# Two-layer transformer kernel: the expert stage is computed with features on partitions

## The diff under test

The gate weights and the up weights now stand in the array, and 256 tokens move through at a time, so that the results have features on partitions and the transposes go. The routing share is then a number for each column, not for each partition. TensorE spreads it: a column of `wtok`, broadcast to 128x128, stands as weights and the identity moves through, which gives the share of each token on every partition. ScalarE copies that to `share`, and GpSimd multiplies it into the tokens (`xw`), which are what the up weights see; so the up product carries the share. VectorE multiplies silu and up product in one instruction for 256 tokens, straight into the operand of the down product (`hT`, now two buffers). The shares of an expert are spread one expert ahead (two experts ahead of the down product); those of the first two stand at the end of the previous turn. Ten of the memory settings that GpSimd makes at the start move behind the first batch's expert stage.

```diff
--- before.py
+++ after.py
@@ -160,9 +160,12 @@
     add("statistics1", ("expert_mul0", (0, 0)), ("expert_mul0", (0, 1)), "normalize1")
     for e in range(EXPERTS):
         for half in range(2):
+            if half == 0 and e < EXPERTS - 2:
+                add(("expert_share0", e + 2))
             if e < EXPERTS - 1:
                 add(("expert_in0", (e + 1, half)), ("expert_mul0", (e + 1, half)))
-            add((("expert_turn0", "expert_out0")[half], e))
+            if half:
+                add(("expert_out0", e))
             add(*[name for name, at in CHAIN if at == 2 * e + half])
             maxima0(max0_by_half[2 * e + half])
             maxima1(MAX1_BY_HALF[2 * e + half])
@@ -233,8 +236,9 @@
             add(("values0", s - 1))
         if kb in (1, 3):
             add(("weights0", s // 2))
-    add(("ffn_turn1", NB - 1), ("values0", 15), ("copy_out0", 3), ("ffn_out1", NB - 1), "result1",
-        ("turn_out0", 3), ("divide0", 3), "turn_heads0", "valuesn", "out0", ("expert_inn", (0, 0)), ("expert_inn", (0, 1)), "att0")
+    add(("ffn_turn1", NB - 1), ("values0", 15), ("copy_out0", 3), ("expert_sharen", 0), ("ffn_out1", NB - 1), "result1",
+        ("turn_out0", 3), ("divide0", 3), ("expert_sharen", 1), "turn_heads0", "valuesn", "out0", ("expert_inn", (0, 0)),
+        ("expert_inn", (0, 1)), "att0")
     return order
 
 
@@ -386,8 +390,9 @@
         wtok = sb("wtok", [P, NB, EXPERTS])
         wsec = sb("wsec", [P, NB, EXPERTS])
         sg = sb("sg", [P, NB, C])
-        hb = [sb(f"hb{n}", [P, NB, C]) for n in range(2)]
-        hT = sb("hT", [P, T])
+        share = [sb(f"share{n}", [P, T]) for n in range(2)]
+        xw = [sb(f"xw{n}", [P, T]) for n in range(2)]
+        hT = [sb(f"hT{n}", [P, T]) for n in range(2)]
 
 
         x1 = sb("x1", [P, NB, C])
@@ -421,8 +426,8 @@
 
 
         hf_last = wgu[:, :, :].rearrange("p e f -> p (e f)")[:, 0:NB * FF].rearrange("p (t f) -> p t f", t=NB)
-        hb_flat = [h[:, :, :].rearrange("p t c -> p (t c)") for h in hb]
-        ffn_rooms = {False: (xn[1], hf, (qval, qmag)), True: (xs, hf_last, hb_flat)}
+        sgT = sg[:, :, :].rearrange("p t c -> p (t c)")
+        ffn_rooms = {False: (xn[1], hf, (qval, qmag)), True: (xs, hf_last, hT)}
 
 
         dq = [nc.dram_tensor(f"dq{n}", [SPLITS, C, T], BF16).ap() for n in range(2)]
@@ -494,8 +499,9 @@
         gu_psum = sig("gu_psum", 2 * EXPERTS)
         silu_done = sig("silu_done", 2 * EXPERTS)
         h_ready = sig("h_ready", 2 * EXPERTS)
-        hT_psum = sig("hT_psum", EXPERTS)
-        hT_ready = sig("hT_ready", EXPERTS)
+        share_psum = sig("share_psum", EXPERTS)
+        share_copied = sig("share_copied", EXPERTS)
+        xw_ready = sig("xw_ready", EXPERTS)
         expert_done = sig("expert_done", EXPERTS)
         moe_added = sig("moe_added", 1)
         x1_ready = sig("x1_ready", 1)
@@ -546,6 +552,10 @@
 
             return scores[1] if e == 0 else gu_ps
 
+        def token_half(half):
+
+            return slice(2 * P * half, 2 * P * half + 2 * P)
+
         def half_probs(n):
 
             n %= 2 * RING
@@ -761,27 +771,34 @@
                         pe.wait_ge(o_normed[0], at(o_normed[0], previous, 4))
                     else:
                         pe.wait_ge(onT_ready[0], at(onT_ready[0], previous, 1))
-                for t in (2 * half, 2 * half + 1):
-                    last = nc.tensor.matmul(gu_bank(e)[:, 256 * t:256 * t + 256], xnT[:, blk(t)], wgu[:, e, :],
+                bank = gu_bank(e)[:, 512 * half:512 * half + 512]
+                nc.tensor.matmul(bank[:, 0:256], wgu[:, e, 0:C], xnT[:, token_half(half)], start=True, stop=True)
+                pe.wait_ge(xw_ready, at(xw_ready, b, e + 1))
+                nc.tensor.matmul(bank[:, 256:512], wgu[:, e, C:2 * C], xw[e % 2][:, token_half(half)],
+                                 start=True, stop=True).then_inc(gu_psum, 1)
+
+            def expert_share(b, previous, e):
+
+                if e:
+                    pe.wait_ge(share_copied, at(share_copied, b, e))
+                else:
+                    pe.wait_ge(weights_ready, at(weights_ready, b, 1))
+                    if previous is not None:
+                        pe.wait_ge(o_copied[0], at(o_copied[0], previous, 4))
+                for t in range(NB):
+                    last = nc.tensor.matmul(o_ps[:, blk(t)], wtok[:, t, e:e + 1].broadcast_to([P, P]), cf("ident32"),
                                             start=True, stop=True)
-                last.then_inc(gu_psum, 1)
-
-            def expert_turn(b, e):
+                last.then_inc(share_psum, 1)
+
+            def expert_out(b, previous, e):
                 pe.wait_ge(h_ready, at(h_ready, b, 2 * e + 2))
-                if e:
-                    pe.wait_ge(hT_ready, at(hT_ready, b, e))
-                transposes([o_ps[:, blk(t)] for t in range(NB)], [hb[e % 2][:, t, :] for t in range(NB)],
-                           cf("ident32"), hT_psum)
-
-            def expert_out(b, previous, e):
-                pe.wait_ge(hT_ready, at(hT_ready, b, e + 1))
                 if e == 0 and previous is not None:
                     pe.wait_ge(x1_ready, at(x1_ready, previous, 1))
                 elif e == 0:
                     pe.wait_ge(logits_ready, at(logits_ready, b, 1))
                 for t in range(NB):
 
-                    last = nc.tensor.matmul(y_ps[:, blk(t)], hT[:, blk(t)], wdown0[:, e, :], start=(e == 0 and t == 0),
+                    last = nc.tensor.matmul(y_ps[:, blk(t)], hT[e % 2][:, blk(t)], wdown0[:, e, :], start=(e == 0 and t == 0),
                                             stop=(e == EXPERTS - 1 and t == NB - 1), skip_group_check=True)
                 last.then_inc(expert_done, 1)
 
@@ -1105,8 +1122,10 @@
                         expert_in(b, previous, *k)
                     elif name == "expert_inn":
                         expert_in(b, i, *k)
-                    elif name == "expert_turn0":
-                        expert_turn(b, k)
+                    elif name == "expert_share0":
+                        expert_share(b, previous, k)
+                    elif name == "expert_sharen":
+                        expert_share(b, i, k)
                     elif name == "expert_out0":
                         expert_out(b, previous, k)
                     elif name == "score0":
@@ -1181,6 +1200,8 @@
             pe.wait_ge(wqk_ready, 1)
             project_in0(0, None)
             values_in0(0, None)
+            expert_share(0, None, 0)
+            expert_share(0, None, 1)
             pe.wait_ge(two_experts_loaded, 16 * N_EXPERTS[0])
             expert_in(0, None, 0, 0)
             expert_in(0, None, 0, 1)
@@ -1335,11 +1356,10 @@
             def expert_product(b, e, half):
                 dve.wait_ge(silu_done, at(silu_done, b, 2 * e + half + 1))
                 if e >= 2:
-                    dve.wait_ge(hT_psum, at(hT_psum, b, e - 1))
-                for t in (2 * half, 2 * half + 1):
-                    last = nc.vector.scalar_tensor_tensor(hb[e % 2][:, t, :], sg[:, t, :], wtok[:, t, e:e + 1],
-                                                          gu_bank(e)[:, 256 * t + C:256 * t + 256], ALU.mult, ALU.mult)
-                last.then_inc(h_ready, 1)
+                    dve.wait_ge(expert_done, at(expert_done, b, e - 1))
+                tokens = token_half(half)
+                nc.vector.tensor_tensor(hT[e % 2][:, tokens], sgT[:, tokens],
+                                        gu_bank(e)[:, 512 * half + 256:512 * half + 512], ALU.mult).then_inc(h_ready, 1)
 
             def maxima0(b, first, n):
                 qb, heads = MAX_TILES0[n]
@@ -1613,15 +1633,14 @@
                 act.wait_ge(gu_psum, at(gu_psum, b, 2 * e + half + 1))
                 if e:
                     act.wait_ge(h_ready, at(h_ready, b, 2 * e - 1 + half))
-                two = slice(2 * half, 2 * half + 2)
-                nc.scalar.activation(sg[:, two, :], gu_bank(e)[:, :].rearrange("p (t w) -> p t w", t=NB)[:, two, 0:C],
+                nc.scalar.activation(sgT[:, token_half(half)], gu_bank(e)[:, 512 * half:512 * half + 256],
                                      ACT.Silu).then_inc(silu_done, 1)
 
-            def expert_copy(b, e):
-                act.wait_ge(hT_psum, at(hT_psum, b, e + 1))
-                if e:
-                    act.wait_ge(expert_done, at(expert_done, b, e))
-                copy(hT[:, :], o_ps[:, :], hT_ready)
+            def expert_share(b, e):
+                act.wait_ge(share_psum, at(share_psum, b, e + 1))
+                if e >= 2:
+                    act.wait_ge(xw_ready, at(xw_ready, b, e - 1))
+                copy(share[e % 2][:, :], o_ps[:, :], share_copied)
 
             def exponentials0(b, n):
                 s, heads = EXP_TILES0[n]
@@ -1701,8 +1720,8 @@
                         values_in0(b)
                     elif name in ("expert_in0", "expert_inn"):
                         expert_silu(b, *k)
```

(24 more changed lines are left out.)

## The program it belongs to

```python
xn = _layernorm(x)                                   # x: (4, 512, 128) f32
logits = xn @ router_w + router_b                    # (tokens, 8)
topk_weights, topk_indices = lax.top_k(logits, k=2)
topk_weights = softmax(topk_weights)
# for each token and each of its two experts e:
h = silu(xn @ we_gate[e]) * (xn @ we_up[e])          # we_*: (8, 128, 128) f32
y += topk_weight * (h @ we_down[e])
x = x + attention0(xn) + y
# layer 1: attention over the 64 best keys, and an FP4-quantized feed-forward part
```

## The kernel as it stood

| what | value |
|---|---|
| median of 3 runs | 674.92 us (670.79 to 680.91) |
| time of the profiled execution | 676.58 us |
| its span | 674.8 us |
| mean granted TensorE clock | 0.924 of full speed |
| TensorE matmul busy | 554.8 us (82%), 4469 instructions |
| VectorE busy | 473.0 us (70%), 1180 instructions |
| ScalarE busy | 257.8 us (38%), 476 instructions |
| GpSimd busy | 116.6 us (17%), 214 instructions |

### One profiled run, no edit

How to read it: one execution, slowest core, us unless ns; L and a number is a source line. 1 busy time by engine, 2 the same in 40 slices (tenths; PEclk the granted TensorE clock), 3 DMA queues, 4 the chain that set the end, 5 groups by cost and what they waited for, 6 DMA issues and landing times.

```text
span 674.8 us, 11594 instructions
## 1 busy us (share of the span) xinstructions
PE 554.8 (82%) x4469; PEld 352.3 (52%) x4469; DVE 473.0 (70%) x1180; ACT 257.8 (38%) x476; POOL 116.6 (17%) x214
## 2 busy tenths in 40 slices
PE   4995777897898798898888798898789795768686
PEld 3784224675555345775545335676546243445443
DVE  3797784689776776588776685589875476867651
ACT  4331635440333575340332575341332572320331
POOL 2700332100200153000200152100200253000200
PEclk9997879999899899898899899898999799776797
DMA  6510103032000103032000103022000000050000
GB/s 187 134 41 19 48 1 93 1 103 81 2 4 1 50 1 111 1 103 81 2 2 2 50 1 110 1 85 84 2 2 2 3 1 17 10 158 1 1 3 16
DMA packets 19831, 27.31 MB, mean 40 GB/s; under 512 B 3009, under 2 KB 18881, under 8 KB 19009
## 3 DMA queue, kind: packets, MB, share of 16 engines
q1 hardware_dynamic: 17664, 25.54, 12.7%
q10 hardware_dynamic: 2112, 1.05, 0.5%
HBM read 18.25 MB, written 7.93 MB: 39 GB/s over the span
## 4 chain that ended last, share of the span: by engine, by line
PE 49%; DVE 32%; ACT 8%; issue 7%; POOL 2%; DMA 1%; SPq 0%; DVEq 0%; ACTq 0%; POOLq 0%
DVE negm L1350 5%; PE gu_ps L765 5%; PE o_ps L850 5%; DVE negm L1427 4%; PE o_ps L1012 3%; PE scores L983 3%; PE y_ps L784 3%; PE scores L966 3%; ACT probs L1632 3%; PE scores L971 2%; PE o_ps L1018 2%; PE scores L833 2%; PE gu_ps L692 2%; DVE xn L1260 2%; ACT probs L1669 2%
## 5 line engine op out<-in xcount | busy, mean ns | idle before, releaser
L1632 ACT ACTIVATE probs<-scores 128x512 f32<-128x512 f32 (+1 forms) x176 | 84.7, 577 | 39.1 <-PE scores L833 38.3
L1809 POOL TENSOR_SCALAR_AFFINE_SELECT probs<-probs 128x128 f32<-128x128 f32 (+2 forms) x176 | 68.0, 390 | 150.9 <-ACT probs L1632 145.3
L1669 ACT ACTIVATE probs<-scores 128x1024 f32<-128x1024 f32 x44 | 44.5, 1023 | 87.4 <-PE scores L987 72.3
L1350 DVE TENSOR_REDUCE negm<-scores 128x1 f32<-128x512 f32 (+3 forms) x113 | 69.8, 665 | 4.8 <-PE scores L813 4.2
L833 PE MATMUL scores<-qs,ks 99*128 99x512 bf16 (+3 forms) x256 | 57.0, 325 | 12.0 <-DVE kparts L1269 5.5
L1427 DVE TENSOR_REDUCE negm<-scores 128x4 f32<-128x768 f32 (+1 forms) x56 | 54.4, 992 | 17.6 <-PE scores L971 16.5
L765 PE MATMUL gu_ps<-wgu,xnT 128*128 128x256 f32 x224 | 61.1, 396 | 1.2 <-issue 1.2
L850 PE MATMUL o_ps<-probs,vaug 128*16 128x128 f32 (+3 forms) x512 | 52.5, 484 | 7.3 <-DVE oraw L1286 5.1
L1835 POOL TENSOR_TENSOR probs<-probs,const 128x1024 f32<-128x1024 f32 x8 | 18.9, 2384 | 227.1 <-ACT probs L1669 227.1
L833 PEld LDWEIGHTS scores<-qs,ks 99*128 99x128 bf16 x256 | 22.2, 100 | 56.6 <-ACT probs L1632 34.7
L1286 DVE COPY oraw<-o_ps 128x512 f32<-128x512 f32 x32 | 22.1, 689 | 37.4 <-PE o_ps L850 22.1
(11 more groups left out here) (226 smaller groups left out, 1078.2 us busy)
## 6 DMA issues: line engine op xcount, KB each, us to landing
dq<-qparts SPq DMA_DIRECT2D x8, 384.0 KB, 2.5
qs<-dq SPq DMA_DIRECT2D x8, 384.0 KB
dk<-kparts SPq DMA_DIRECT2D x4, 528.0 KB, 2.9
ks<-dk SPq DMA_DIRECT2D x4, 528.0 KB
qs<-dq SPq DMA_DIRECT2D x8, 256.0 KB
dk<-kparts SPq DMA_DIRECT2D x4, 384.0 KB, 2.5
ks<-dk SPq DMA_DIRECT2D x4, 384.0 KB
ks<-dk SPq DMA_DIRECT2D x4, 352.0 KB
```

Source lines behind the costliest of these rows:

```text
L1350: nc.vector.tensor_reduce(negm[0][:, qb, heads[0]:heads[0] + k], src, AX.X, ALU.max, negate=True).then_inc(max_done[0], 1)
L1632: nc.scalar.activation(half_probs(n)[:, 0:w], score_banks[n % 4][:, 0:w], ACT.Exp, scale=SCALE).then_inc(exp_done[0], 1)
L1669: nc.scalar.activation(probs[n % RING][:, :], scores[SCORE_TILES1.index(("exp1", n)) % 2][:, :], ACT.Exp, scale=SCALE).then_inc(exp_done[1 ...
L1809: nc.gpsimd.affine_select(diagonal, diagonal, [[0, len(heads)], [1, P]], ALU.is_ge, 0.0, base=0, channel_multiplier=-1).then_inc(later_zer ...
```

## Measured

New time over old: 1.0309, so slower.

The changed kernel takes 695.41 us (median of 4 runs, 693.38 to 699.05), the kernel before 677.09 us beside it (4 runs, 670.79 to 680.91). The ratio is 1.0309 with an interval of 1.0209 to 1.0408: 3.1% slower. The profiled execution has a span of 691.7 us where the kernel before had 674.8.

What follows compares the result with a forecast made beforehand. TensorE was taken to set the expert stage's pace. 14.3 us of passes less 5 hidden, plus 2 for the first batch and 2 for GpSimd, less 2 for shorter waits, gave 11 us more: 686 us, range 675 to 699.

Steps and rivals of the forecast that it cites:

- What bounds the stage: Expert stage: TensorE sets the pace, busy 35.95 us of a 38 us stretch at full granted clock, VectorE 28.97.
- The passes: TensorE, each expert: four f32 share products (0.89 us) replace four transposes (0.44); 14.3 us over four batches, perhaps 5 hidden.
- The collision with GpSimd: Expert stage: 32 GpSimd multiplications of 1.27 us each slow VectorE work from SBUF; 2 us added.
- The first batch's new chain: First batch: router weights, share product, copy, GpSimd, then up product form a new chain; about 2 us once.
- VectorE's relief: Expert stage: one VectorE product of 256 columns (about 0.42 us) replaces two (0.60 together); 11.5 us, mostly off the chain.
- Shorter waits at each expert's turn: Expert stage, at each expert's turn: shorter waits pay back 2 us, bringing 13 us at most to 11 us.
- The likeliest case: Whole kernel: time within 2% of the kernel before, chance 0.55.

## Afterwards

### Why the prediction was right in direction and short in size

**The main cause.** Two costs together make the kernel slower, and each alone is enough for most of it: the multiplications on GpSimd, which hold VectorE up while they run, and the second pass that TensorE needs to spread the shares. The changed kernel took 695.41 us. With both taken away it took 681.75 us and the kernel before 676.39, 5.4 us of loss (0.7%) where the change has 18.3 (3.1%). With the multiplication alone left out, and the shares with it, it took 691.49 us; with the passes alone halved, by spreading the shares with transposes, 697.27 us. When, from the kernel with both taken away, a multiplication of the same size was put back that no engine waits for, it was 700.24 us: the collision costs, not the dependence.

**What bounds the stage: half right.** The prediction had TensorE set the pace, since it was busy 35.95 of 38 us. The kernel before with its transposes made twice (683.93 us, 677.34 without) answers that: 10.6 us more of TensorE work in the three later stages lengthened them by 2.2 us. That flatters the hiding, since two of these stages had a granted clock of 0.96 before and 1.00 in that run; in the one at 1.00 in both, 3.5 us of work made 43.85 us into 45.71, so about half of it showed. Only in the first batch's stage did the passes count in full: 44.9 us, and 41.3 with one-pass spreads.

**The passes, 14.3 us less 5 hidden: the price of one was right.** The share product takes 0.89 us for each expert where the transposes took 0.44. Once the multiplication is left out, the passes are worth 691.49 - 681.75 = 9.7 us, close to the 9.3 forecast. While it is in, they are worth nothing that can be measured (695.41 us with them, 697.27 with half of them).

**The collision with GpSimd, put at 2 us: this is the term that failed.** It was found in the trace (four normalizations 2.05 us instead of 1.12 beside one GpSimd operation) and taken for a small one. In the changed kernel they take 3.02 us beside two, and TensorE idles for 1.91, 3.12 and 3.12 us in the three later batches until they end (0.98, 2.26 and 2.25 with the multiplication left out, so about 0.9 us of each is its doing). TensorE's granted clock over 6 us behind that was 0.72, 0.51 and 1.00, so the same idle time brought a fall once and none the other time. Leaving the multiplication out brought the three later stages from 143.2 us to 134.0; the kernel before has 134.5. About half of these 9.2 us is the collision itself: at full clock the changed kernel's stage took 46.14 us, and the stages without the multiplication 44.6 to 44.8. The other half came with the clock, in the stages that took 48.00 and 49.05 us at 0.96 and 0.93. With one-pass spreads the multiplication costs 697.27 - 681.75 = 15.5 us, or 14.5 if each is taken over the kernel before beside it. The Trainium skill, page "SBUF — State Buffer", section "Who interferes with whom", says that GpSimd and VectorE share one pair of ports under an exclusive lock, that VectorE needs it for single-source operations in a two-port mode and for operations with two inputs in SBUF, and that a reduction never does. The traces agree: beside multiplications on GpSimd, in the kernel with one-pass spreads, a `tensor_scalar` went from 0.35 to 1.44 us and an operation with two inputs in SBUF from 0.35 to 1.11, while the reductions kept about 0.68 us and the expert product, which reads one operand from PSUM, never took over 0.42. The page's rule names which instructions to look for on the chain; the prediction counted them all as one lump.

**The first batch's new chain, put at 2 us: about twice that.** VectorE's first expert product starts at 28.12 us instead of 20.90. With passes and multiplications both gone, the first stage still took 40.4 us where the kernel before had 36.2. By the traces the reason is order, which no run tested: gate and up of the first expert used to run while the router was at work, and now stand behind the spread of two experts' shares. A part is the clock: in the changed kernel the two spreads took 2.07 us each after 5.46 us of idle time; with filler work ahead of them the first took 1.06. In the kernel with both costs gone the first spreads and gate and up products also ran at half their later speed, which by their durations is about 2 us of the 4.2 (an estimate: 1.12, 1.11, 1.06 and 1.06 us where later ones took 0.60, 0.60, 0.59 and 0.59). The Trainium skill, page "TensorE: Matmul & The Clock Gate", section "What's actually happening", says that the throttled clock is the default and activity releases it. This trace agrees: the granted clock was 0.50 over each of the two spreads behind the idle time, and the share product at 27.77 us took 1.05 us again.

**VectorE's relief: cheap, and worth little.** One product of 256 columns took 0.42 us as forecast. VectorE's busy time fell by 6.6 us in all, and no stage became shorter than before by it while the multiplication ran.

**Shorter waits at each expert's turn, put at 2 us back: seen only without the collision.** With both costs gone the three later stages summed to 131.3 us where the kernel before has 134.5; at full clock a stage took 43.2 or 43.3 us and not 43.85, so about 0.6 us for each stage is not the clock. How much of it is shorter waits and how much VectorE's lighter load was not separated.

**The number.** 686 us was forecast, in a range of 675 to 699, and 695.4 came. The likeliest case was named as within 2%; it was slower by 3.1%, which had been given 0.40. By the profiles the GpSimd term was 7 us too small and the first batch's chain 2, which together make the 9 us between. That this sum closes is partly luck: the two costs do not add, the passes came out as forecast only with the multiplication gone, and half of the GpSimd term is a clock that fell in two stages of three. What stays open is the remaining 5.4 us with both costs gone, which hold all else that the change moved, such as the order, the ScalarE copies and the memory settings. In the profile of that run (a span of 677.6 us, 674.8 before) the first stage is 4.2 us longer, the three later ones 3.2 shorter and the rest 1.8 longer, and no run put the first expert's gate and up back ahead of the router.

### What to carry to other kernels

Before work is moved to an idle GpSimd, list the VectorE instructions that will run beside it: in these traces `tensor_scalar` (0.35 to 1.44 us), a cast from SBUF (0.59 to 2.88) and operations with two SBUF inputs (0.35 to 1.11) were held up until about the end of the GpSimd operation, reductions (0.68) and operations with one operand in PSUM (0.42) did not. A VectorE delay that TensorE waits for can cost more than itself, since the clock may fall behind the gap: a stage with the same gap took 46.14 us at full clock and 49.05 where it fell. Where two engines are close to the limit, take suspects away together as well as one by one: here the change lost 3.1%, with one suspect gone 2.9 or 2.1%, with both 0.7%.

### What the runs showed of the hardware that was not expected

- Memory settings on GpSimd hold VectorE as multiplications do, and for longer: four normalizations took 5.41 us beside a setting of 4.79 us (alone 1.12), a cast 2.88 us beside one of 3.51 us (alone 0.59).
- The delay was one-sided in these traces. All 32 multiplications of the changed kernel took 1.26 to 1.28 us, while VectorE instructions beside them took up to nearly four times their time (1.30 us for a normalization of 0.34).
- A transpose of a column that is broadcast over the free dimension spreads a number of each token to all partitions, in one f32 pass (0.44 us for four blocks, where the product with the identity took 0.89).
- The same idle time of TensorE ahead of the same instruction does not always lower its clock: after 3.12 us the next 6 us had a granted clock of 0.51 in one batch and 1.00 in another of the same execution.
